# One pair of FFN chunks scaled and rounded on GpSimd, one left tap moved to VectorE, FFN half reordered, last batch finished by token tile

## The edit

- Chunk 1 goes from SIDE to PLAIN: its left tap is made on VectorE, and neither ScalarE nor GpSimd has work for it.
- Chunks 0 and 1 (pair 0) are scaled and rounded on GpSimd in two passes of 1,024 columns for every batch but the last. ScalarE copies the spread scale out of PSUM for it, 512 columns, and VectorE's rounding waits for that copy too. The pair's weights in `w2t` are scaled by 2^-24 to fit.
- `contract` of a batch comes one turn later, both of its halves before `turn_top`, and taps, silu and expansions have a new order on every engine, also in the stretch in which attention ends and the FFN begins.
- The last batch is rounded by VectorE for one tile of 128 tokens and all 8 chunks at a time, and contracted tile by tile. All other contractions are issued ahead of its `turn_top`, and matmuls without use (`keep_warm`) stand before, between and behind its two turns. Its last two tiles are stored separately.
- The output copy has two buffers, and some early buffers share memory to make room.

The diff, without the buffers, the order of the single calls of the first three batches and smaller waits:

```diff
 SC = H // QH
 VC = HC - 1
-SIDE = (1, 2, 3, 4, 5, 6)
-PLAIN = (0,)
+POOL_PAIR = 0
+SIDE = (2, 3, 4, 5, 6)
+PLAIN = (0, 1)
 EMB_SCALE = 0.15
 LN_EPS = 1e-5
 QMAX = 127.0
...
-        emb = sb("emb", [P, D], F32)
+        shared = sb("shared", [P, TT, D], F32)
+        emb = shared[:, 0, :]
         emb_tab = sb("emb_tab", [P, D], BF16)
-        t1 = sb("t1", [P, 512], BF16)
-        t2 = sb("t2", [P, 512], BF16)
+        t1_t2 = sb("t1_t2", [P, 512], F32)
+        t1, t2 = (t1_t2[:, n * D:(n + 1) * D].bitcast(BF16) for n in range(2))
...
                  sb("hid_q", [P, HC, T], F16)[:, :, :]]
-        o_copy = sb("o_copy", [P, TT, D], F32)
+        o_copy = [sb("o_copy", [P, TT, D], F32), shared]
...
 
         @block.tensor
         def _(pe):
 
-            def keep_warm(n):
+            def keep_warm(n, o=bank[5]):
...
@@ -528,45 +531,51 @@
             def spread_scale(b, r):
 
                 pe.wait_ge(s["hs_chain"], 2 * b + 2)
-                wait(pe, s["hid_rounded"], 4 * b)
+                wait(pe, s["hid_rounded"], 3 * b)
+                wait(pe, s["scale_ready"], b)
                 for t in range(TT):
                     mm = nc.tensor.transpose(bank[5][:, t * P:(t + 1) * P], ht[:, r, 3, t:t + 1].broadcast_to([P, P]), ident)
                 mm.then_inc(s["hs_psum"], 1)
 
+            def rounded(r, c, t):
+
+                if c // 2 == POOL_PAIR:
+                    v = hid_q[r][:, 2 * POOL_PAIR:2 * POOL_PAIR + 2, :].rearrange("p c t -> p (c t)")
+                    return v.rearrange("p (t k) -> p k t", k=2)[:, c % 2, t * P:(t + 1) * P]
+                return hid_q[r][:, c, t * P:(t + 1) * P]
+
             def contract(b, r, u):
 
-                pe.wait_ge(s["hid_rounded"], 4 * b + 4)
+                pe.wait_ge(s["hid_rounded"], 3 * b + 3)
+                pe.wait_ge(s["pool_rounded"], b + 1)
                 wait(pe, o_copied[u], b)
                 if b == 0:
                     pe.wait_ge(s["h1_ready"], 2 * B)
                 for t in (2 * u, 2 * u + 1):
                     o = bank[6 + u][:, (t % 2) * D:(t % 2 + 1) * D]
                     for c in range(HC):
-                        mm = nc.tensor.matmul(o, hid_q[r][:, c, t * P:(t + 1) * P], w2t[:, c, :],
+                        mm = nc.tensor.matmul(o, rounded(r, c, t), w2t[:, c, :],
                                               start=(c == 0), stop=(c == HC - 1))
                 mm.then_inc(o_psum[u], 1)
 
-            def contract_last():
-
-                for q in range(HC // 2):
-                    pe.wait_ge(s["hid_rounded"], 4 * (B - 1) + q + 1)
-                    if q == 0:
-                        pe.wait_ge(s["silu_last"], B)
-                    for t in range(TT):
-                        for c in (2 * q, 2 * q + 1):
-                            mm = nc.tensor.matmul(bank[t][:, 0:D],
-                                                  hid_q[(B - 1) % 2][:, c, t * P:(t + 1) * P], w2t[:, c, :],
-                                                  start=(c == 0), stop=(c == HC - 1))
-                        if q == HC // 2 - 1:
-                            mm.then_inc(s["last_psum"], 1)
+            def contract_last(t):
+
+                pe.wait_ge(s["hid_rounded"], 3 * (B - 1) + t + 1)
+                for c in range(HC):
...
             def feed(i, par):
 
                 live = stages(i)
-                if live[0] and i < B - 1:
-                    contract(i, par, 0)
+                if live[-1]:
+                    contract(i - 1, 1 - par, 0)
                 if live[2]:
-                    expand(i + 2, 5)
+                    for c in range(3, 6):
+                        expand(i + 2, c)
+                if live[-1]:
+                    contract(i - 1, 1 - par, 1)
                 if live[1]:
                     turn_top(i + 1)
                 if live[2]:
@@ -574,16 +583,13 @@
                     expand(i + 2, 7)
                 if live[1]:
                     spread_scale(i + 1, 1 - par)
+                if live[3]:
+                    expand(i + 3, 0)
                 if live[2]:
                     convolve(i + 2)
                 if live[3]:
-                    expand(i + 3, 0)
                     expand(i + 3, 1)
-                if live[0] and i < B - 1:
-                    contract(i, par, 1)
-                if live[3]:
-                    for c in range(2, 5):
-                        expand(i + 3, c)
+                    expand(i + 3, 2)
...
@@ -623,11 +629,23 @@
             expand(2, 0)
             expand(2, 1)
             convolve(1)
-            for c in range(2, 5):
-                expand(2, c)
-            for i in range(B):
+            expand(2, 2)
+            for i in range(B - 2):
                 feed(i, i % 2)
-            contract_last()
+            contract(B - 3, 1, 0)
+            contract(B - 3, 1, 1)
+            contract(B - 2, 0, 0)
+            contract(B - 2, 0, 1)
+            pe.wait_ge(s["silu_last"], B)
+            pe.wait_ge(tap_right[4], B)
+            pe.wait_ge(side_ready[4], B)
+            keep_warm(8, bank[0])
+            turn_top(B - 1)
+            keep_warm(8, bank[0])
+            spread_scale(B - 1, 1)
+            keep_warm(8, bank[0])
+            for t in range(TT):
+                contract_last(t)
...
-                    act.wait_ge(s["wq_ready"], 2)
+                    act.wait_ge(s["wq_ready"], 3)
                 act.wait_ge(s["conv_psum"], b + 1)
-                wait(act, s["hid_rounded"], 4 * (b - 2) + 4)
+                wait(act, s["hid_rounded"], 3 * (b - 2) + 3)
                 nc.scalar.activation(pair(r, HC // 2 - 1)[:, 1, :], bank[VC % 4][:, :], ACT.Silu,
                                      bias=cb[:, VC:HC]).then_inc(s["silu_last"], 1)
+
+            def copy_scale(b):
+
+                act.wait_ge(s["hs_psum"], b + 1)
+                wait(act, s["pool_scaled"], b)
+                nc.scalar.activation(scale_row, bank[5][:, :], ACT.Copy, scale=1.0 / TINY).then_inc(s["scale_ready"], 1)
 
             def output_scale(b, r):
...
                 act.wait_ge(s["out_scale"], b + 1)
                 act.wait_ge(o_psum[u], b + 1)
-                wait(act, s["out_ready"], b)
+                wait(act, s["out_ready"], b - 1)
                 for t in (2 * u, 2 * u + 1):
-                    o = nc.scalar.activation(o_copy[:, t, :], bank[6 + u][:, (t % 2) * D:(t % 2 + 1) * D], ACT.Copy,
+                    o = nc.scalar.activation(o_copy[r][:, t, :], bank[6 + u][:, (t % 2) * D:(t % 2 + 1) * D], ACT.Copy,
...
             def feed(i, par):
 
                 live = stages(i)
-                if live[2]:
-                    middle_tap(i + 2, 6)
-                    silu(i + 2, par, 2)
-                if live[3]:
-                    left_tap(i + 3, 1)
+                if live[3]:
                     middle_tap(i + 3, 0)
                     middle_tap(i + 3, 1)
                 if live[2]:
                     silu_last(i + 2, par)
+                if live[3]:
+                    left_tap(i + 3, 2)
+                if live[2]:
                     silu(i + 2, par, 3)
-                if live[0] and i < B - 1:
+                if live[0]:
                     put_o(i, par, 0)
                 if live[3]:
-                    left_tap(i + 3, 2)
                     left_tap(i + 3, 3)
+                    middle_tap(i + 3, 3)
+                    left_tap(i + 3, 4)
                     middle_tap(i + 3, 2)
-                    left_tap(i + 3, 4)
                 if live[1]:
                     output_scale(i + 1, 1 - par)
                 if live[3]:
-                    middle_tap(i + 3, 3)
-                if live[0] and i < B - 1:
+                    silu(i + 3, 1 - par, 0)
+                if live[0]:
                     put_o(i, par, 1)
                 if live[3]:
-                    silu(i + 3, 1 - par, 0)
+                    left_tap(i + 3, 5)
                     middle_tap(i + 3, 4)
-                    left_tap(i + 3, 5)
+                    middle_tap(i + 3, 5)
+                    copy_last(i + 3)
+                if live[2]:
+                    copy_scale(i + 2)
+                if live[3]:
+                    silu(i + 3, 1 - par, 1)
                     left_tap(i + 3, 6)
-                    copy_last(i + 3)
-                    middle_tap(i + 3, 5)
-                    silu(i + 3, 1 - par, 1)
+                    middle_tap(i + 3, 6)
+                    silu(i + 3, 1 - par, 2)
 
             for c in range(SC):
                 exponent(B - 1, 1, c)
             for t in range(3):
...
@@ -1051,59 +1090,74 @@
                 nc.gpsimd.tensor_tensor(pre[:, c % 4, 1:T], pre[:, c % 4, 1:T], side[SIDE.index(c)][:, 1:T],
                                         ALU.add).then_inc(side_added[c], 1)
 
+            def round_pooled(b, r):
+
+                q = POOL_PAIR
+                v = hid[:, r, 2 * q:2 * q + 2, :].rearrange("p c t -> p (c t)")
+                g = v.rearrange("p (t k) -> p t k", k=2)
```

(228 more changed lines are left out.)

78 lines of the change are left out of this document (38 added, 40 removed).

## The computation

```python
def act_quant(x):
    scale = 127.0 / jnp.clip(jnp.max(jnp.abs(x), axis=-1, keepdims=True), 1e-05)
    return jnp.clip(jnp.round(x * scale), -128, 127) / scale

h = bit_linear(x, w1)                      # act_quant(x) @ weight_quant(w1).T, to 1024
h = depthwise_conv1d(h.transpose(0, 2, 1), conv_w, conv_b)   # 3 taps along the tokens
h = silu(h.transpose(0, 2, 1))
return bit_linear(h, w2)                   # one scale per token over all 1024 values, to 256
...
h = h + _L0_attn_ref(_layernorm(h, axis=-1), w_attn, w_proj)
h = h + _L0_ffn_ref(_layernorm(h, axis=-1), w1, conv_w, conv_b, w2)
```

## The kernel as it stood

| | |
|---|---|
| median of 3 runs | 277.32 us (273.08 to 278.69) |
| the profiled execution | 277.46 us, span 275.7 us |
| TensorE busy | 246.9 us (90%) |
| VectorE (DVE) busy | 225.1 us (82%) |
| ScalarE (ACT) busy | 212.6 us (77%) |
| GpSimd (POOL) busy | 167.7 us (61%) |
| chain that ended last | PE 47%, ACT 27%, issue 11%, DVE 8%, POOL 4% |
| `find_top`, 8 times | 35.3 us, the first at 140.2 us, the last at 255.5 us |

### Its profile

One profiled execution on the slowest core, in us unless ns is written; L12 is line 12 of the kernel. 1 busy time (PEld: TensorE's weight loads), 2 busy tenths in 40 slices (PEclk: granted clock), 3 DMA queues, 4 the chain that ended last, 5 costly groups with the idle time before them and its releaser, 6 DMA issues.

```text
span 275.7 us, 4167 instructions
## 1 busy us (share of the span) xinstructions
PE 246.9 (90%) x1342; PEld 153.5 (56%) x1342; DVE 225.1 (82%) x385; ACT 212.6 (77%) x364; POOL 167.7 (61%) x156
## 2 busy tenths in 40 slices
PE   7885999999999999999998778989899898988583
PEld 4632397676767676567665334545545454544462
DVE  4888566887877777756899989999999999999673
ACT  5673643776777767899999999998989999899320
POOL 3006420559797979769567967967384775738503
PEclk9999557999999999999999999999999999999668
DMA  6700000000322304040003004030202020020224
GB/s 208 314 0 2 1 0 2 0 1 12 66 39 40 63 16 76 2 77 0 2 0 76 0 5 76 0 76 2 76 1 80 0 76 0 2 76 1 76 80 152
DMA packets 22214, 12.26 MB, mean 44 GB/s; under 512 B 17216, under 2 KB 21568, under 8 KB 21936
## 3 DMA queue, kind: packets, MB, share of 16 engines
q1 hardware_dynamic: 22192, 11.99, 15.9%
HBM read 3.60 MB, written 4.19 MB: 28 GB/s over the span
## 4 chain that ended last, share of the span: by engine, by line
PE 47%; ACT 27%; issue 11%; DVE 8%; POOL 4%; DMA 1%; ACTq 1%; SPq 1%; DVEq 0%; POOLq 0%
PE bank L387 10%; PE bank L410 8%; ACT pre L794 7%; ACT hid L815 5%; PE bank L373 4%; PE bank L372 3%; PE bank L502 3%; ACT o_copy L838 3%; PE bank L352 3%; POOL pre L1051 3%; PE bank L545 2%; PE bank L397 2%; ACT r L785 2%; PE bank L513 2%; DVE r L1342 2%
## 5 line engine op out<-in xcount | busy, mean ns | idle before, releaser
L502 PE MATMUL bank<-xs_t,w1t 128*128 128x512 f16 x256 | 61.9, 379 | 4.8 <-issue 2.4
L992 POOL TENSOR_TENSOR hid<-hid,count 128x1024 f32<-128x1024 f32 x16 | 37.5, 2357 | 21.5 <-ACT hid L683 21.5
L1051 POOL TENSOR_TENSOR pre<-pre,wa 128x511 f32<-128x511 f32 x24 | 30.2, 1271 | 31.4 <-DVE pre L1332 31.4
L794 ACT ACTIVATE pre<-bank,cb,cws 128x512 f32<-128x512 f32 x56 | 43.5, 791 | 1.1
L502 PEld LDWEIGHTS bank<-xs_t,w1t 128*128 128x128 f16 x256 | 23.8, 98 | 34.5 <-issue 6.1
L1332 DVE SCALAR_TENSOR_TENSOR pre<-bank,cws,pre 128x511 f32<-128x511 f32 x56 | 40.4, 741 | 2.7 <-ACT pre L794 2.2
L387 PEld LDWEIGHTS bank<-v_blk,hid 128*128 128x128 f32 x256 | 34.2, 209 | 3.9 <-issue 1.9
L1342 DVE TENSOR_REDUCE r<-hid 128x512 f32<-128x4096 f32 x8 | 35.3, 4419 | 0.8 <-ACT hid L815 0.4
L815 ACT ACTIVATE hid<-pre 128x1024 f32<-128x1024 f32 (+1 forms) x32 | 33.8, 1056 | 2.5 <-POOL pre L1051 2.4
L387 PE MATMUL bank<-v_blk,hid 128*128 128x68 f32 x256 | 35.0, 293 | 0.0
L410 PE MATMUL bank<-wp,y_t 128*128 128x256 f32 x128 | 33.0, 388 | 0.0
(11 more groups left out here) (151 smaller groups left out, 490.1 us busy)
## 6 DMA issues: line engine op xcount, KB each, us to landing
out<-h SPq DMA_DIRECT2D x7, 512.0 KB, 2.8
hid<-in_w SPq DMA_DIRECT2D x2, 1024.0 KB, 7.6
wa<-in_w_attn SPq DMA_DIRECT2D x1, 768.0 KB, 4.6
out<-h SPq DMA_DIRECT2D x2, 256.0 KB, 3.0
wp<-in_w_proj SPq DMA_DIRECT2D x1, 256.0 KB, 8.9
emb<-in_emb SPq DMA_DIRECT2D x1, 128.0 KB, 2.1
r<-in_ck SPq DMA_DIRECT2D x2, 64.0 KB, 1.9
xs_t<-x_half SPq DMA_TRANSPOSE x8, 4.3
```

Of the source, the lines that this page charges most:

```text
L502: mm = nc.tensor.matmul(bank[c % 4][:, :], w1t[:, j, c * P:(c + 1) * P], xs_t[:, b, a, :, j, :], start=(j == 0 and a == 0), stop=(j == DC ...
L794: nc.scalar.activation(pre[:, c % 4, :], bank[c % 4][:, :], ACT.Identity, bias=cb[:, c:c + 1], scale=cws[:, c, 1:2]).then_inc(tap_mid[c], 1)
L992: nc.gpsimd.tensor_tensor(e, e, count[:, r:r + 1, :].broadcast_to([P, 2, T]), ALU.mult).then_inc(s["weighted"], 1)
L1051: nc.gpsimd.tensor_tensor(pre[:, c % 4, 1:T], pre[:, c % 4, 1:T], side[SIDE.index(c)][:, 1:T], ALU.add).then_inc(side_added[c], 1)
```

## Expected

VectorE, the fullest engine over a turn of about 16 us, was taken as the bound. Gains of 2.3 us over five turns, 2.7 at the end and 0.5 entering the FFN made 5.5 of 277.3: 271.8 us, range 267 to 277.

## Timing with the edit

New time over old: 1.0687, so slower.

| | before | changed |
|---|---|---|
| median | 276.08 us (4 runs, 273.08 to 278.69) | 293.35 us (4 runs, 290.71 to 293.76) |
| profiled execution, span | 277.46 us, 275.7 us | 293.23 us, 291.4 us |

The kernel became slower: ratio 1.0687, interval 1.0566 to 1.0809. The kernel before takes now about 273, now about 277 us; its profiled execution is one of the longer ones, while the ratios are formed against its quicker runs, so they lie a little above those of the medians.

The account below looks back on a forecast made before the run.

Parts of the forecast that it names:

- GpSimd takes two long passes for one short one and has the room: Repeating part: GpSimd, busy 13.3 of 20 us, was said to have room for two long passes replacing one short.
- VectorE sheds 0.46 us, the turn can't shrink much further: Repeating part: VectorE loses a 1.21 us rounding pass, gains a 0.75 us left tap; five turns give 2.3 us.
- The end gains 2.7 us: From the last find_top to the kernel's end: several gains less about 1 us of added rounding, 2.7 us in sum.
- Two of its terms: Kernel's end: held clock returns about 0.9 us in `turn_top` and `spread_scale`; rounding's end to last sum gains 1.5 us.
- Rounding: Last batch at the kernel's end: rounding by tile adds small instructions to 4.62 us, about 1 us in all.
- The term that failed: Kernel's end: `turn_top` no longer starts behind a contraction, which the change puts ahead of it; gain 1.3 us.
- The start of the FFN gains perhaps 0.5 us: The stretch in which attention turns into the FFN was to gain perhaps 0.5 us.
- The way I named to no gain: Turns: VectorE's rounding waits for TensorE's spread and ScalarE's copy; at 0.5 us a turn, kernel stays about 276 us.

## Looking back

### Why the prediction was wrong

I predicted 271.8 us, in 267 to 277; the kernel took 293.35. The main cause is the hand-over of pair 0 (chunks 0 and 1) to GpSimd. Its second pass takes 3.63 us, and both passes were put where others wait for them: in a loop that goes through every turn (the time of one batch in the repeating part, 16.11 us before and 17.53 after), and ahead of a contraction that stands in TensorE's queue in front of the last batch. The words find_top, `turn_top` and `spread_scale` mean the steps that make a batch's scale: VectorE's reduction over all 8 chunks, and two short steps on TensorE behind it. With the pair back on VectorE and all else of the change left in, the kernel took 273.95 us. With that one pass made of two multiplications (1.04 us), which leaves out the rounding of the pair, it took 279.75.

- **"GpSimd takes two long passes for one short one and has the room."** This step failed, and it is the one that decided the outcome. I looked at how full the engine was (13.3 of 20 us) and not at who waits for its last instruction; nor did I put a length to the second pass. The silu that refills pair 0 waits for it, and from that silu a path leads over ScalarE, VectorE, the last side add and the output sum back to GpSimd: 17.5 us, 9.4 of them GpSimd's, against a turn of 16.1 before. With the second pass cut to 1.04 us the turn was 15.12 us. With the output sum (2.36 us) moved behind the two passes, and all their work left, it was 15.66. How empty the engine was told nothing of this.
- **"VectorE sheds 0.46 us, the turn can't shrink much further."** The two lengths were right (1.22 and 0.75 us), the bound wasn't. With the short pass the turn was 15.12 us, 1.0 less than before: VectorE was busy 0.6 us less of a turn, and its gaps shrank from 0.7 to 0.3 us, so the new order also removed small gaps. Even with the pair on VectorE, which then has more work than before, it was 15.76.
- **"The end gains 2.7 us."** It lost 6.1. Two of its terms held: `turn_top` and `spread_scale` took 0.60 and 0.65 us instead of 1.06 and 1.12, so 0.93 came back; and from the end of rounding to the end of the last sum passed 1.6 us instead of 3.0. Rounding grew by 2.2 us where I had put 1, because one of its small instructions took 1.45 us beside GpSimd's output sum instead of 0.23. One gain I had put at nothing: with the last tiles stored separately, the kernel ended 2.3 us after the last sum instead of 3.4. The term that failed is the start of `turn_top`. I counted 1.3 us as won because the contraction would be issued ahead of it, although half of it stood ahead before the change too, and was what `turn_top` waited behind. Being ahead in the queue helps only if that contraction is done by then: it waited for GpSimd's pass, TensorE stood still for 6.8 us, its granted clock was 0.69 in the contraction that followed, and `turn_top` came 8.6 us after find_top instead of 1.3. With the contraction behind `turn_top` and `spread_scale` it came after 0.05 us, and the kernel took 287.05 instead of 293.35. With the pair on VectorE, where the contraction was done in time, the end took 16.0 us instead of 20.2 in the one profiled execution of the kernel before. This gain of 4.2 is more than I had forecast, as the rounding then has no small instructions (4.6 us) and the store added its 1.1.
- **"The start of the FFN gains perhaps 0.5 us."** It lost: the third find_top came 1.9 to 3.0 us later than before in every variant. 1.9 of this stands with the pair on VectorE too, and the short pass didn't bring it back (180.09 us against 180.18), so GpSimd's long pass isn't its cause. The first find_top spreads too, and it goes with TensorE's clock: where the granted clock of 20 to 60 us was 0.74, it started at 141.1 to 141.3 us (four executions, the changed kernel among them), where it was 0.79, at 140.0 to 140.2 (three, the kernel before among them), and where it was 0.87, at 139.3 (one). But the variants that were earlier there had lost most of it by the third find_top, which they reached at 179.2 to 180.3. From the first to the third passed 37.1 us before and 37.9 to 40.2 in all others. Which call of the new order costs that wasn't tried, and the cause stays open.
- **The way I named to no gain** was VectorE's rounding waiting for ScalarE's copy, at 0.5 us a turn. The wait itself took 0.2 us. But the copy is one of the links of the loop: I had priced the link and hadn't followed what stands ahead of it and behind it. What the turn would be with this wait alone taken out wasn't tried.

With both orders changed (the output sum behind the two passes, the contraction behind `turn_top` and `spread_scale`) and every pass as slow as it was, the kernel took 278.0 us: 15.4 of the 17.3 us that were lost came back by order alone, with GpSimd's work unchanged.

### What to carry to other kernels

Before work goes to an idle engine, follow its last instruction round: who waits for it, what that releases, and when the engine is needed again. If the sum of that way round exceeds the turn, the busy share of the engine is no comfort. Moving off the way whatever nobody on it waits for (here an output sum of 2.4 us) can give nearly as much as shortening the work: 1.9 us a turn, where 2.6 us less of work gave 2.4. And in front of the last critical step issue only what is sure to be finished by then; all else belongs behind it.

### What the runs showed of the hardware

- GpSimd's instruction with constants on 1,024 columns of 32 bits took 1.05 us with multiplication and multiplication, addition and multiplication, or multiplication and addition, and 2.78 us with one addition alone. With two additions it took 3.63 us, with large and with small constants, and with a 16-bit and a 32-bit result. The Trainium skill, "GPSIMD Engine Reference", section 4.1, calls one-input operations there "roughly line-rate". The forms with a multiplication, about 1 ns a column, agree with it; one addition alone, with 2.7 ns a column, and two, with 3.5, don't, and for them the measurement decides.
- VectorE's small 16-bit instruction, 256 columns in place, took 0.23 us, but 1.45 us when GpSimd's output sum ran beside it: in the changed kernel it started at 281.87 and ended at 283.32 us, GpSimd's pass at 283.23. With the second pass made of two multiplications it ended at 269.72 (GpSimd 269.63), with the contraction behind `turn_top` at 273.46 (273.38): each time 0.08 or 0.09 us after GpSimd's pass. The product of 1,024 columns, 32 bits to 16, beside the same sum kept its 1.22 us, and the sum its 2.35. By the Trainium skill, "Advanced Engine Details and Errata", section "VectorE Performance Modes", the faster modes with two ports share one of them with GpSimd, and the two block each other. These traces agree as far as VectorE waiting for GpSimd goes; whether a GpSimd pass waits for VectorE they don't show.
- TensorE's clock answered the wait at the end: after 6.8 us without a matmul the granted clock was 0.69 in the stretch of the 32 matmuls of the contraction, which took 5.18 us; the same 32 took 3.66 us at 1.00 with both orders changed.
